# A source row sent through DRAM instead of TensorE's transposes, in a three-layer graph attention kernel

### What does this kernel compute?

```python
Wh = jnp.matmul(h, W)
s_i = Wh @ a[:F_out, 0]
s_j = Wh @ a[F_out:, 0]
e = leaky(s_i[:, :, None] + s_j[:, None, :])          # slope 0.2
e = jnp.where(adj > 0, e, -9e15)
attention = softmax(e, axis=1)
h_prime = einsum('bij,bjf->bif', attention, Wh)
out = x + leaky(h_prime)
```

### Which lines change?

For every graph but the last, `row3` takes the other way. The sync engine stores `sc3.rel` (128 x 4) to DRAM and, once that has landed, loads it back to all partitions, into the slot of `reach_row` that the fourth head of layer 1 also uses. ScalarE sorts it by node into `row3` in SBUF, waits for that copy, and writes a copy scaled by 0.2 into the PSUM bank. VectorE's passes read the same two operands in exchanged places. The load of the fourth head's row waits for ScalarE's sorting copy. TensorE no longer makes the four transposes. On VectorE, layer 2's peak stands ahead of both first passes of `weights3`. The last graph keeps the old way.

```diff
 def by_act(s, name):
+    if name == "row3":
+        return not s.last
     return name in [f"q1_{h}" for h in range(HEADS) if s.t >= FROM_DRAM_SINCE[h]]
...
@@ sync
+                if s.tail and not s.last:
+                    n = s.tail.n
+                    sp.wait_ge(reach_made[2], n + 1)
+                    sp.wait_ge(rel3_landed, n * 16)
+                    sp.dma_start(rel3_dram, sc3.rel[:, :, 0]).then_inc(rel3_stored, 16)
+                    sp.wait_ge(rel3_stored, n * 16 + 16)
+                    sp.wait_ge(rows_written, ROWS_ACT.before(s))
+                    sp.wait_ge(row_landed[HEADS - 1], (s.front or s.back).n * 16)
+                    sp.dma_start(reach_row[:, HEADS - 1, :], spread(rel3_dram.rearrange("(o p) c -> o (p c)", o=1))
+                                 ).then_inc(rel3_landed, 16)
                 if s.front:
                     n = s.front.n
                     sp.wait_ge(reach_made[0], n + 1)
...
                     for h in range(HEADS):
+                        if h == HEADS - 1 and s.tail:
+                            sp.wait_ge(row3_made, s.tail.n + 1)
                         if by_act(s, f"q1_{h}"):
...
@@ scalar, low_row
                 use, k = ROWS.use(s, "row3")
-                act.wait_ge(rows_full, ROWS_PE.use(s, "row3")[0] + 1)
-                nc.scalar.activation(row3[:], rows_b[k][:], ACT.Copy, scale=SLOPE).then_inc(low_row_made, 1)
+                if s.last:
+                    act.wait_ge(rows_full, ROWS_PE.use(s, "row3")[0] + 1)
+                    nc.scalar.activation(row3[:], rows_b[k][:], ACT.Copy, scale=SLOPE).then_inc(low_row_made, 1)
+                else:
+                    act.wait_ge(rel3_landed, s.tail.n * 16 + 16)
+                    nc.scalar.copy(by_chunk(row3[:]), by_node(reach_row[:, HEADS - 1, :])).then_inc(row3_made, 1)
+                    act.wait_ge(rows_free, use - 1)
+                    act.wait_ge(row3_made, s.tail.n + 1)
+                    nc.scalar.activation(rows_b[k][:], row3[:], ACT.Copy, scale=SLOPE).then_inc(rows_written, 1)
...
@@ vector, scores3
                 top(s, "3", sc3)
+                if not s.last:
+                    dve.wait_ge(rel3_stored, s.tail.n * 16)
...
@@ vector, exponents3
-                dve.wait_ge(low_row_made, s.tail.n + 1)
+                if s.last:
+                    dve.wait_ge(low_row_made, 1)
+                    low, row = row3[:], rows_b[k][:]
+                else:
+                    rows_ready(s, "row3")
+                    low, row = rows_b[k][:], row3[:]
                 for c in range(NC):
                     into = prob3[s.tail.slot][:, c, :]
-                    nc.vector.scalar_tensor_tensor(out=into, in0=row3[:], scalar=low_col[:, c:c + 1],
-                                                   in1=rows_b[k][:], op0=ALU.add, op1=ALU.max).then_inc(expo_made, 1)
+                    nc.vector.scalar_tensor_tensor(out=into, in0=low, scalar=low_col[:, c:c + 1],
+                                                   in1=row, op0=ALU.add, op1=ALU.max).then_inc(expo_made, 1)
...
@@ vector, step
                 if s.tail:
                     exponents3(s)
+                if s.back:
+                    peak(s, "2", 1, xl2[:, :, DIM:DIM + 1], sc2)
                 if s.tail and not s.last:
                     weights3(s, 0)
-                if s.back:
-                    peak(s, "2", 1, xl2[:, :, DIM:DIM + 1], sc2)
-                if s.tail and not s.last:
                     weights3(s, 1)
...
@@ tensor, step
-                if s.tail and s.t != 2:
+                if s.last:
                     spread_row(s, "row3", sc3.rel, reach_made[2], s.tail.n + 1)
...
-                if s.tail and s.t == 2:
-                    spread_row(s, "row3", sc3.rel, reach_made[2], s.tail.n + 1)
```

More of the change, by code:

```diff
@@ L232, in gat_block @@
         reach_dram = nc.dram_tensor("reach_dram", (HEADS, P, NC), F32).ap()
+        rel3_dram = nc.dram_tensor("rel3_dram", (P, NC), F32).ap()
         low_col = sb("low_col", [P, NC])
@@ L294, in gat_block @@
         reach_stored = sem("reach_stored")
+        rel3_stored = sem("rel3_stored")
+        rel3_landed = sem("rel3_landed")
+        row3_made = sem("row3_made")
         row_landed = [sem(f"row_landed{h}") for h in range(HEADS)]
@@ L1006, in step @@
                     exponents3(s)
-                if s.tail and not s.last:
-                    weights3(s, 0)
                 if s.back:
@@ L1011, in step @@
                 if s.tail and not s.last:
+                    weights3(s, 0)
                     weights3(s, 1)
```

### Where does the old version spend its time?

One profiled execution on the slowest core, in us unless ns is written; L12 is line 12 of the kernel. 1 busy time (PEld: TensorE's weight loads), 2 busy tenths in 40 slices (PEclk: granted clock), 3 DMA queues, 4 the chain that ended last, 5 costly groups with the idle time before them and its releaser, 6 DMA issues.

```text
span 837.6 us, 16780 instructions
## 1 busy us (share of the span) xinstructions
PE 814.3 (97%) x6119; PEld 772.8 (92%) x6119; DVE 658.2 (79%) x1769; ACT 577.7 (69%) x1226; POOL 363.2 (43%) x373
## 2 busy tenths in 40 slices
PE   8988979999999999999999999999999999999997
PEld 8888969999999999999999999999999999999986
DVE  5757778796978879697887979788797978869664
ACT  3646757676877767787676778767677876765744
POOL 1632534445354444535444454544535454442420
PEclk9999989999999999999999999999999999999999
DMA  6111120311311131131113113121311302011001
GB/s 233 52 52 63 52 64 2 101 51 52 101 51 57 47 101 51 53 101 51 53 51 101 51 52 101 36 68 51 102 52 52 101 26 78 26 42 36 2 26 50
DMA packets 43920, 52.19 MB, mean 62 GB/s; under 512 B 10288, under 2 KB 27584, under 8 KB 43840
## 3 DMA queue, kind: packets, MB, share of 16 engines
q1 hardware_dynamic: 43840, 51.13, 19.0%
HBM read 42.61 MB, written 8.52 MB: 61 GB/s over the span
## 4 chain that ended last, share of the span: by engine, by line
PE 94%; DVE 3%; ACT 1%; issue 1%; DMA 0%; POOL 0%; DVEq 0%; ACTq 0%
PE sums L1226 41%; PE proj L1192 28%; PE sums L1265 12%; PE turn L1178 3%; PE turn L1243 3%; PE rows L1209 2%; PE turn L1312 2%; PE rows L1201 1%; DVE prob L888 1%; PE sums L1280 1%; DVE prob L932 0%; DMA x_in<-in_x 0%; DVE prob L942 0%; DVE halves L816 0%; POOL rstd L406 0%
## 5 line engine op out<-in xcount | busy, mean ns | idle before, releaser
L1226 PE MATMUL sums<-y,prob 128*128 128x129 f32 x2048 | 246.8, 278 | 2.0 <-issue 1.5
L1226 PEld LDWEIGHTS sums<-y,prob 128*128 128x128 f32 x2048 | 240.3, 195 | 3.9 <-issue 2.1
L888 DVE SCALAR_TENSOR_TENSOR prob<-rows,r,mask 128x512 f32<-128x512 f32 x320 | 222.8, 743 | 8.8 <-PE rows L1209 8.8
L1192 PE MATMUL proj<-w,hT 128*128 128x264 f32 (+2 forms) x1152 | 153.1, 290 | 0.6 <-DVE w L760 0.6
L486 ACT COPY xl<-proj 128x258 f32<-128x258 f32 (+2 forms) x256 | 96.2, 376 | 78.3 <-PE proj L1192 76.6
L1192 PEld LDWEIGHTS proj<-w,hT 128*128 128x128 f32 x1152 | 144.8, 190 | 2.5 <-issue 0.6
L425 POOL TENSOR_TENSOR hT<-whole,hT 128x512 fp32r<-128x512 f32 x60 | 77.4, 1301 | 135.8 <-ACT hT L501 135.8
L425 POOL TENSOR_TENSOR h2T<-whole,h2T 128x512 fp32r<-128x512 f32 x64 | 89.6, 1400 | 95.2 <-ACT h2T L501 95.2
L1226 PE MATMUL sums<-xl,prob 128*128 128x257 f32 x512 | 115.3, 382 | 0.0
L1265 PE MATMUL sums<-xl,prob 128*128 128x256 f32 x480 | 110.5, 378 | 0.0
L1226 PEld LDWEIGHTS sums<-xl,prob 128*128 128x128 f32 x512 | 95.6, 189 | 16.1 <-DVE z L904 2.3
(11 more groups left out here) (109 smaller groups left out, 1070.4 us busy)
## 6 DMA issues: line engine op xcount, KB each, us to landing
adj_in<-in_adj SPq DMA_DIRECT2D x16, 1024.0 KB, 5.1
reach_row<-reach_dram SPq DMA_DIRECT2D x60, 256.0 KB, 3.7
x_in<-in_x SPq DMA_DIRECT2D x16, 512.0 KB, 3.8
out_x<-o SPq DMA_DIRECT2D x15, 512.0 KB, 3.0
prob<-in_L_gnn_W SPq DMA_DIRECT2D x1, 512.0 KB, 4.7
xl<-in_L_gnn_W SPq DMA_DIRECT2D x1, 512.0 KB, 7.5
out_x<-prob SPq DMA_DIRECT2D x2, 256.0 KB, 2.1
xl<-in_L_gnn_W SPq DMA_DIRECT2D x1, 256.0 KB, 7.7
```

Source lines behind the costliest of these rows:

```text
L888: nc.vector.scalar_tensor_tensor(out=into[:, c, :], in0=rows_b[k][:], scalar=sc.r[:, c, i:i + 1], in1=mask[b.slot][:, c, :], op0=ALU.max, ...
L1192: last = nc.tensor.matmul(proj_b[b][:, 0:n], parts[a][:, k, c * P:(c + 1) * P], w[v][k], start=(k == 0 and a == 0 and v == 0), stop=(k == ...
L1226: last = nc.tensor.matmul(sums_b[k][:, j * n:(j + 1) * n], weight[:, c, d * P:(d + 1) * P], y(c), start=(c == 0), stop=(c == NC - 1))
```

### How fast was the old version?

| what | value |
|---|---|
| median of 3 runs | 841.82 us (838.27 to 841.95) |
| profiled execution: its time, its span | 839.38 us, 837.6 us |
| granted TensorE clock, mean | 0.989 |
| TensorE busy | 814.3 us, 97% of the span |
| VectorE busy | 658.2 us, 79% |
| ScalarE busy | 577.7 us, 69% |
| GpSimd busy | 363.2 us, 43% |
| chain that ended last | TensorE 94%, VectorE 3%, ScalarE 1% |
| transposes of `rel` into `rows` | 64 in 16 groups of four |
| scaled copy `row` on ScalarE | 16, median 605 ns |

### Did it help?

The edit hardly moved the run time (+0.49%).

| | before | after |
|---|---|---|
| median, 20 runs each | 839.62 us | 843.46 us |
| ratio | | 1.0049 (95% interval 1.0038 to 1.0060) |
| profiled execution, span | 837.6 us | 842.6 us |
| TensorE busy | 814.3 us | 812.5 us |
| ScalarE busy | 577.7 us | 590.4 us |

The change made the kernel slower, by about half a per cent. TensorE works 60 matmuls less (6059 for 6119) and waits more.

What follows compares the result with a forecast made beforehand. The prediction took TensorE to bound the kernel. Fifteen steps, each keeping 0.2 us of the 0.44 us saved, gain 3 us, for a forecast of 838.6 us, with 834 to 848 us as the range.

Steps and rivals of the forecast that it cites:

- TensorE bounds the kernel; four transposes take 0.44 us of each step, 6.6 us at most: Layer 3's row on TensorE: dropping four transposes in fifteen steps takes off 15 x 0.44 = 6.6 us, the most possible.
- The row lands in time for ScalarE: Row through DRAM: lands at about 404 us, ScalarE reached its copy at 404.3 us, so little or no wait.
- VectorE's four passes start about 1 us later: Layer 3's passes on VectorE, behind ScalarE's sorting copy of 1.09 us and scaled copy of 0.60 us: about 1 us later.
- The earlier peak takes a few tenths back: VectorE's order: layer 2's earlier peak recovers a few tenths of a us of the later start.
- Some 0.7 us of slack at the fourth of VectorE's nine passes: VectorE 0.6 us late, TensorE 0.44 us early overdraw 0.7 us slack by about 0.3 us, leaving roughly 0.2 us per step.
- Fifteen equal steps: Whole kernel: the same gain of 0.2 us in each of fifteen steps, 15 x 0.2 = 3 us.

### Why was the prediction wrong, and where the expected gain went?

In a steady step, the six kernels of this table follow one rule. "Start" is the time from the store of layer 1's column, a mark that stands once in every step, to VectorE's first pass of head 0's weights (layer 1). "Step" is the time from mark to mark.

| kernel | start, us | step, us | step - start | ratio to before |
|---|---|---|---|---|
| before | 9.24 | 49.10 | 39.86 | 1 |
| before, peak of layer 2 moved ahead | 9.59 | 49.46 | 39.87 | 1.0058 |
| row through DRAM, old order | 9.27 | 49.15 | 39.88 | 1.0034 |
| row through DRAM, new order (the change) | 9.31 | 49.17 | 39.86 | 1.0049 |
| the change, row not sorted | 9.13 | 49.01 | 39.88 | 0.9997 |
| row through DRAM, not sorted, old order | 8.78 | 48.66 | 39.88 | 0.9952 |

**The main cause.** TensorE's 0.44 us in each step are worth something only if VectorE reaches its head passes 0.44 us sooner as well, and each half of the change prevents that by itself. In the change ScalarE makes a sorting copy (1.11 us) and then the scaled one (0.60 us) where it made one (0.60 us), so layer 3's four passes on VectorE start 358.84 - 356.31 = 2.53 us after the mark where they started 1.71 us after it. And layer 2's peak, moved ahead, has to wait for ScalarE's copy of the projection's fourth part whenever VectorE is early. Without the sort, which leaves the nodes in the wrong order, and with the old order of VectorE's work, the row still going through DRAM, the step fell to 48.66 us and the kernel took 835.98 us, 0.48% under the kernel before (interval 0.28 to 0.69%). Either half alone is enough to lose all or most of that: with the old order and the sort the step is 49.15 us, without the sort and with the new order 49.01 us. So the two costs overlap and don't add: the later one counts.

Point by point:

- *TensorE bounds the kernel; four transposes take 0.44 us of each step, 6.6 us at most.* The size was right, to the hundredth (49.10 less 48.66 us). That TensorE alone bounded it was wrong. It stood at 97% busy and the chain showed 94% of it, but in the kernel before VectorE's `z`, the pass that reads layer 1's finished sums out of their PSUM bank, ended at 370.16 us and TensorE began to refill that bank at 370.22 us. Two chains were in balance, and the profile shows only the one that came last. Both start from TensorE's transpose of layer 2's peak, which ended at 361.04 us, 6.89 us after the mark, and for whose result (`top`) VectorE had waited. With the change it ended 6.45 us after the mark, so the 0.44 us did arrive there; but VectorE, still at layer 3's weights, took up `top` 7.01 us after the mark where it had been 6.92 us. With neither the sort nor the new order `top` came 0.45 us sooner as well, and the gain went through. By the Trainium skill, page "Perfetto Trace Analysis", section "Identifying the Most-Contended Engine", one takes the busiest engine and works on it first. The runs here differ: 0.44 us taken off the busiest engine in each step won nothing while VectorE came later.
- *The row lands in time for ScalarE.* Right in all steady steps but two: in the step shown the load was issued at 352.34 us and took 4.0 us, so it landed at about 356.3 us, and the copy began at 356.92 us. In two others the row landed late and made the step 0.06 and 0.23 us longer. With both transfers taken out the steady step stayed at 49.19 us, and VectorE's wait at 2.04 us for 2.03.
- *VectorE's four passes start about 1 us later.* Right; 0.82 us.
- *The earlier peak takes a few tenths back.* This step failed, and in its sign. Put alone into the kernel before, that order costs 0.35 us of VectorE's chain in a step and makes the kernel 0.58% slower, since VectorE then idles for 1.06 us. Beside the slow row it costs next to nothing (49.17 for 49.15 us), as the row's lateness already covers the time up to the copy. It takes nothing back in a steady step either. Only at the end of the kernel did it help, by one profile each: from the last mark to the end it took 92.26 us with the new order and 93.4 us with the old.
- *Some 0.7 us of slack at the fourth of VectorE's nine passes for layer 1, where it would be 0.6 us late, so 0.2 of the 0.44 us remain.* This step failed too, and its sum is off by itself: 0.44 us less the 0.3 us overdrawn leaves 0.14 us, not 0.2 us. The slack was read at the first hand-over, the sums of head 0, and nothing was overdrawn there: these sums began 368.22 - 356.31 = 11.91 us after the mark, for 12.35 us before, the full 0.44 us sooner. The second hand-over, `z`, has no slack, and there TensorE lost it again: the sums of head 0 took 3.92 us for 3.73 us, and TensorE then stood idle for 0.31 us. Most of the lateness of 0.82 us was taken up ahead of the nine passes, in idle time of VectorE before the peak and before `top` (the latter 0.41 us, waiting for TensorE's transpose); what was left made the step 0.07 us longer instead of 0.2 us shorter.
- *Fifteen equal steps.* One of them isn't like the rest. In the step after the last first layer there is little between the row's store and its use: ScalarE waited 1.64 us for the row, and TensorE 1.30 us for ScalarE. Without the transfers the stretch from the last mark to the end was 1.6 us shorter, and with the four transposes put back in this step only, 1.26 us shorter. The forecast's sum had no term for it. The base of that sum was off too: the median before was taken as 841.82 us from three runs, from which 3 us gained gives 838.8 and not 838.6 us, and twenty runs gave 839.62 us.

**What adds up and what doesn't.** The medians differ by 3.8 us. The trace places 1.45 us in twelve steady steps (0.07 us each, and three longer ones), 1.67 us in the last stretch, and 0.32 us less in the first steps of layer 3, together 2.8 us. Of the three longer steps two come from a row that landed late. In the third ScalarE stood idle for 0.37 us between its two copies; it did so without the transfers too, and why stays open. The remaining 2.2 us between the two spans lie ahead of any work of layer 3, where the granted clock was 0.86 and 0.91 in the first two stretches for 0.93 and 0.95. The profiled runs with the order alone, with the old way in the last stretch and without the transfers show about the same long second stretch (38.4 to 38.8 us for 37.5), those with the old order don't, nor does the one with the new order and no sort.

Taken at the same mean granted clock, the two kernels differ by less than their medians: 842.0 us for 839.4 us at 0.991, 842.8 us for 840.2 us at 0.989. The runs of the kernel after had a median clock of 0.988, those of the kernel before that were made beside the experiments 0.991. So about 1 of the 3.8 us goes with the clock. Whether that has to do with the change at all stays open.

The slowest of the six, the order alone, is explained without it: twelve steady steps give 4.35 us and the last stretch 0.7 us (91.3 for 90.6 us), and its median lay 5.1 us over that of the kernel before.

### What carries over to other kernels?

When the bounding engine has no idle time in a stretch, look at each place where another engine hands over to it and read how long that engine had been done; where it is next to nothing (0.06 us here), there are two chains, and work taken from the first is won only as far as the second gets shorter as well. An idle time of 0.4 us may be cheaper than the order that removes it: ask what the moved instruction waits for, and what had filled that time. When two small changes are made together, run each alone, since their costs can overlap so that undoing either one shows next to nothing; and count the steps at the end of a pipeline apart, where a transfer has nothing to hide behind.

### What did the runs show of the hardware?

ScalarE's copy of 128 x 512 float32 in SBUF took 1.11 us when it read every fourth element (16 bytes apart) and 0.62 us when it read straight, with the sort taken out. The Trainium skill, page "SBUF — State Buffer", section "Door 1: The DMA port swizzle", says that accesses which cross to a new 16-byte line each time pay a penalty; the two times here agree.

A tensor_scalar of 128 x 4 on VectorE (`rel` of layer 3) took 1.17 us in the fourteen steps of the kernel before in which a GpSimd pass had begun 0.14 us before it, and ended with that pass. The same instruction took 0.23 us in the two steps in which none ran beside it. In one of the fourteen:

```profile
396.54 1.29 POOL L425 TENSOR_TENSOR h2T<-whole,h2T 128x512 fp32r<-128x512 f32 x1 [1.37 <-ACT h2T L501]
...
397.77 0.22 DVE L877 TENSOR_SCALAR low_col<-xl,top 128x4 f32<-128x4 f32 x1
```

GpSimd's pass ended at 397.83 us, `rel` at 396.69 + 1.17 = 397.86 us. The Trainium skill, page "SBUF — State Buffer", section "Who interferes with whom", says that VectorE and GpSimd share a pair of ports that one of them holds for a whole instruction while the other is blocked, and counts tensor_scalar among the operations that can take it. The trace agrees. It put the start of the row's way through DRAM off by about 0.9 us, for which at most the two steady steps paid in which the row landed late.
